# A decoder layer on eight cores: the decay's chain set ahead of and between the first two chunks, constants written by GpSimd

**Profile.** The page is one execution under the profiler, slowest core; times in us unless marked ns, Lnnn a source line. Parts: engine busy times, 40 slices in busy tenths (PEclk is TensorE's granted clock), DMA queues, the critical chain, the costliest instruction groups (busy, mean ns, idle before and its releaser), DMA issues.

```text
span 296.6 us, 4254 instructions; the slowest of 8 cores (294.0 to 296.6 us)
## 1 busy us (share of the span) xinstructions
PE 280.9 (95%) x1403; PEld 223.0 (75%) x1411; DVE 271.4 (91%) x414; ACT 237.5 (80%) x446; POOL 51.9 (17%) x44
## 2 busy tenths in 40 slices
PE   6778899999999999999899999999999998989996
PEld 2456677777777878777688888888888876768885
DVE  2489799999999999998999989989999998999992
ACT  3389699779779788995999998987987786867840
POOL 1041016415235145050002101101101000000000
PEclk9979799999999999999999999999999999999999
DMA  6999999999969888989889999999987963899101
GB/s 156 275 352 338 348 328 345 333 341 323 325 233 283 257 299 281 284 302 296 313 233 303 335 344 336 350 348 317 305 291 272 301 225 133 276 296 323 66 0 35
DMA packets 13414, 82.30 MB, mean 277 GB/s; under 512 B 1744, under 2 KB 2256, under 8 KB 3920
## 3 DMA queue, kind: packets, MB, share of 16 engines
q1 hardware_dynamic: 13392, 82.03, 83.9%
HBM read 81.76 MB, written 0.26 MB: 277 GB/s over the span
## 4 chain that ended last, share of the span: by engine, by line
PE 61%; DVE 27%; DMA 4%; issue 3%; ACT 3%; SPq 1%; DVEq 0%; ACTq 0%
DVE w_low L593 17%; PE ps_proj L120 11%; PE ps_proj L122 11%; PE ps_proj L121 10%; PE ps_out L120 5%; PE ps_out L121 5%; PE ps_out L122 5%; PE ps_turn L1069 4%; DMA raw<-in_v 4%; PE ps_score L1169 2%; PE ps_y L1180 2%; PE ps_y L1129 2%; ACT w_high L316 2%; PE ps_side L1069 1%; PE ps_score L1119 1%
## 5 line engine op out<-in xcount | busy, mean ns | idle before, releaser
L593 DVE TENSOR_TENSOR w_low<-raw,w_high 128x1024 fp32r<-128x1024 f32 x150 | 191.0, 1316 | 8.3 <-ACT w_high L316 8.1
L316 ACT ACTIVATE w_high<-raw 128x1024 fp32r<-128x1024 f32 x150 | 149.6, 1062 | 10.8 <-DMA raw<-in_k 3.6
L120 PE MATMUL ps_proj<-w_high,xt_high 128*128 128x512 f32 x152 | 67.1, 441 | 5.6 <-DVE w_low L593 3.3
L122 PE MATMUL ps_proj<-w_high,xt_low 128*128 128x512 f32 x152 | 61.3, 403 | 0.0
L121 PE MATMUL ps_proj<-w_low,xt_high 128*128 128x512 f32 x152 | 61.3, 403 | 0.0
L120 PEld LDWEIGHTS ps_proj<-w_high,xt_high 128*128 128x128 f32 x152 | 29.6, 195 | 16.0 <-DVE w_low L593 6.3
L122 PEld LDWEIGHTS ps_proj<-w_high,xt_low 128*128 128x128 f32 x152 | 29.7, 195 | 6.9
L121 PEld LDWEIGHTS ps_proj<-w_low,xt_high 128*128 128x128 f32 x152 | 29.7, 195 | 6.8 <-issue 1.7
L120 PE MATMUL ps_out<-w_high,left_high 128*128 128x512 f32 x76 | 32.3, 425 | 1.3 <-DVE left_low L753 0.9
L121 PE MATMUL ps_out<-w_low,left_high 128*128 128x512 f32 x76 | 30.1, 395 | 0.0
L122 PE MATMUL ps_out<-w_high,left_low 128*128 128x512 f32 x76 | 30.0, 395 | 0.0
(11 more groups left out here) (196 smaller groups left out, 412.4 us busy)
## 6 DMA issues: line engine op xcount, KB each, us to landing
raw<-in_gu SPq DMA_DIRECT2D x10, 1024.0 KB, 5.7
raw<-in_q SPq DMA_DIRECT2D x8, 1024.0 KB, 14.7
raw<-in_gate SPq DMA_DIRECT2D x8, 1024.0 KB, 13.7
raw<-in_o SPq DMA_DIRECT2D x8, 1024.0 KB, 8.2
raw<-in_xk SPq DMA_DIRECT2D x8, 1024.0 KB, 6.5
raw<-in_xv SPq DMA_DIRECT2D x8, 1024.0 KB, 7.2
raw<-in_xq SPq DMA_DIRECT2D x8, 1024.0 KB, 8.3
raw<-in_xo SPq DMA_DIRECT2D x8, 1024.0 KB, 7.4
```

The lines of the kernel that those rows point to most:

```text
L120: pe.matmul(out, lh, rh, start=first, stop=False)
L122: return pe.matmul(out, ll, rh, start=False, stop=last)
L316: act.activation(w_high[:, c % SPLIT, half(h), :], raw[:, c % RAW, half(h), :], ACT.Copy).then_inc(act_high, 1)
L593: dve.tensor_tensor(w_low[:, c % SPLIT, half(h), :], raw[:, c % RAW, half(h), :], w_high[:, c % SPLIT, half(h), :].bitcast(F32), ALU.subtr ...
```

**Timings so far.**

| What | Value |
|---|---|
| Time, median of 3 runs | 298.13 us |
| The profiled execution's own time | 298.39 us |
| Its span on the slowest core (spans of all: 294.0 to 296.6 us) | 296.6 us |
| PE (TensorE matmul) busy | 280.9 us (95%) |
| DVE (VectorE) busy | 271.4 us (91%) |
| ACT (ScalarE) busy | 237.5 us (80%) |
| POOL (GpSimd) busy | 51.9 us (17%) |
| Loaded from memory | 81.76 MB, 277 GB/s over the span |
| Highs, L316: 150 activations | 149.6 us, 1062 ns each |
| Lows, L593: 150 subtractions | 191.0 us, 1316 ns each |

**Reference program.**

```python
x = x + linear_attention(layernorm(x))     # 32 heads of 128, 8 key/value heads, one chunk of 128 tokens
x = x + cross_attention(layernorm(x), ctx) # 32 heads, position bias and mask
x = x + moe(layernorm(x))                  # 16 experts, top 2, and a shared one

# linear_attention(h), the part that the change touches:
q, k = rope(h @ Wq.T), rope(h @ Wk.T);  v = h @ Wv.T
dt = softplus(h @ Win.T + dt_bias)         # tokens x 32 heads
g = dt * -exp(A_log_bias)
G = cumsum(g, axis=tokens)
decay = where(causal, exp(G[i] - G[j]), 0)
y = ((q @ k.T) * decay) @ (v * dt)
y = y / rms(y) * gnorm_w * silu(h @ Wg.T);  return y @ Wo.T
```

**Patch.** The chain moves ahead in every engine's program. The weights of the dt product, Win, are loaded right behind x, and a small tile `rates` with dt_bias and A_log behind them. TensorE multiplies by Win ahead of chunk k0, with six matmuls on zeros in between; the highs and lows of k0 stand behind the start of the softplus on ScalarE and VectorE; the running sum's matmul stands between k0 and v0, the pieces on VectorE between the lows of v0 and q0, and their transpose ahead of q0's matmuls. The decay of group 0 is exponentiated ahead of the gate's tanh and not behind the third chunk's highs, and the turn of k0 stands behind the first gate chunk. The load of the identity and the constants' `upto` and `causal` are gone: GpSimd writes the identity (as f32 and as bf16), the triangle and the mask with affine_select. The cosines are loaded once per pair of halves and read twice.

```diff
@@ -99,7 +99,7 @@
 
 
 COLUMNS = {}
-for _name, _width in (("cos", P), ("sin", P), ("upto", P), ("causal", P), ("pick", NH), ("dt_bias", NH), ("A_log", NH),
+for _name, _width in (("cos", P // 2), ("sin", P), ("pick", NH),
                       ("gnorm", 1), ("ln_w", KT)):
     _start = sum(w.stop - w.start for w in COLUMNS.values())
     COLUMNS[_name] = slice(_start, _start + _width)
...
@@ -110,6 +110,10 @@
     return tile.rearrange("p (h d) -> p h d", h=HPG)
 
 
+def half_heads(tile):
+    return tile.rearrange("p (s d) -> p s d", s=2 * HPG)
+
+
 def per_head(column):
     return column.unsqueeze(2).broadcast_to([P, HPG, P])
 
...
@@ -275,7 +282,8 @@
     @block.sync
     def _(sp):
         sp.dma_start(x_res[:, :], d["x"]).then_inc(ld_x, 16)
-        sp.dma_start(ident[:, :], d["ident"]).then_inc(ld_ident, 16)
+        sp.dma_start(win_raw[:, :, :], d["win"]).then_inc(ld_win, 16)
+        sp.dma_start(rates[:, :], d["rates"]).then_inc(ld_rates, 16)
         for c, (kind, g) in enumerate(ORDER):
             if c >= RAW:
 
...
@@ -283,7 +291,6 @@
             if c == 0:
                 sp.dma_start(raw[:, 0, half(0), :], d[kind][g][:, half(0), :]).then_inc(ld_first, 16)
                 sp.dma_start(raw[:, 0, half(1), :], d[kind][g][:, half(1), :]).then_inc(ld_raw[0], 16)
-                sp.dma_start(win_raw[:, :, :], d["win"]).then_inc(ld_win, 16)
             else:
                 sp.dma_start(raw[:, c % RAW, :, :], d[kind][g]).then_inc(ld_raw[c % RAW], 16)
             if c == 1:
...
@@ -465,31 +472,30 @@
 
         load_sqrt()
         deviations(0)
-        high(0, (0,))
-        turn_tokens(0)
-        high(0, (1,))
         act.wait_ge(ld_win, 16)
         act.activation(win[:, :, 0, :], win_raw[:, :, :], ACT.Copy).then_inc(act_win, 1)
+        turn_tokens(0)
+        act.wait_ge(ld_rates, 16)
+        act.activation(minus_a[:, :], a_log, ACT.Exp).then_inc(act_dt, 1)
+        act.wait_ge(dve_softplus, 1)
+        act.activation(dt_e[:, :], dt_e[:, :], ACT.Exp).then_inc(act_dt, 1)
+        high(0)
+        act.wait_ge(act_dt, 2)
+        act.activation(dt_e[:, :], dt_e[:, :], ACT.Ln, bias=1.0).then_inc(act_dt, 1)
+        act.wait_ge(dve_softplus, 3)
+        act.activation(ln_dt[:, :], ln_dt[:, :], ACT.Ln).then_inc(act_dt, 1)
         position = 0
         high_due(position)
-        act.wait_ge(ld_const, 16)
-        act.activation(minus_a[:, :], col("A_log"), ACT.Exp).then_inc(act_dt, 1)
         high_due(position + 1)
-
-        act.wait_ge(dve_softplus, 1)
-        act.activation(dt_e[:, :], dt_e[:, :], ACT.Exp).then_inc(act_dt, 1)
-        act.wait_ge(act_dt, 2)
-        act.activation(dt_e[:, :], dt_e[:, :], ACT.Ln, bias=1.0).then_inc(act_dt, 1)
         position += 2
 
         for g in range(NG):
             if g == 0:
                 high_due(position)
-                act.wait_ge(dve_softplus, 3)
-                act.activation(ln_dt[:, :], ln_dt[:, :], ACT.Ln).then_inc(act_dt, 1)
-            if g in (0, 2):
-                store_v(g // 2)
-                store_k_turned(g // 2)
+                store_v(0)
+            if g == 2:
+                store_v(1)
+                store_k_turned(1)
             if g >= 1:
                 high_due(position)
             if g >= 2:
...
@@ -497,13 +503,12 @@
             if g >= 1:
                 square_y(g - 1)
             high_due(position + 1)
-            if g >= 1:
-                exp_decay(g)
+            if g == 0:
+                store_k_turned(0)
+            exp_decay(g)
             gate_tanh(g)
             store_q_turned(g)
             high_due(position + 2)
-            if g == 0:
-                exp_decay(0)
             position += 3
             if g == 3:
                 act.wait_ge(ld_ctx, 16)
...
@@ -653,7 +658,8 @@
                 dve.wait_ge(pe_tq if kind == "q" else pe_tk, g)
             tile = bank(kind, g)
             straight, crossed = summands[kind]
-            dve.tensor_tensor(heads(straight), heads(tile), col("cos").unsqueeze(1).broadcast_to([P, HPG, P]), ALU.mult)
+            dve.tensor_tensor(half_heads(straight), half_heads(tile), col("cos").unsqueeze(1).broadcast_to([P, 2 * HPG, P // 2]),
+                              ALU.mult)
             swapped = tile.rearrange("p (h t d) -> p h t d", h=HPG, t=2)
             sides = crossed.rearrange("p (h t d) -> p h t d", h=HPG, t=2)
             signed = col("sin").rearrange("p (t d) -> p t d", t=2)
...
@@ -777,33 +783,27 @@
         dve.memset(eps[:, :], EPS).then_inc(eps_ready, 1)
         dve.wait_ge(ld_x, 16)
         normalise(0)
-        low(0, 0)
-        low_tokens(0)
-        low(0, 1)
         dve.wait_ge(act_win, 1)
         dve.tensor_tensor(win[:, :, 1, :], win_raw[:, :, :], win[:, :, 0, :].bitcast(F32), ALU.subtract).then_inc(dve_win, 1)
-
-        position = 0
-        low_due(position)
-        dve.wait_ge(ld_const, 16)
-        rope("k", 0)
+        low_tokens(0)
+
+        dve.wait_ge(ld_rates, 16)
         dve.wait_ge(pe_dt, 1)
-        then(dve.tensor_tensor(dt_z[:, :], ps_decay[:, 0:NH], col("dt_bias"), ALU.add))
+        then(dve.tensor_tensor(dt_z[:, :], ps_decay[:, 0:NH], dt_bias, ALU.add))
         then(dve.tensor_tensor(dt_z[:, :], dt_z[:, :], ps_decay[:, NH:2 * NH], ALU.add))
         dve.scalar_tensor_tensor(out=dt_e[:, :], in0=dt_z[:, :], scalar=-1.0, in1=dt_z[:, :], op0=ALU.mult,
                                  op1=ALU.min).then_inc(dve_softplus, 1)
-        low_due(position + 1)
+        low(0)
         dve.wait_ge(act_dt, 3)
         then(dve.scalar_tensor_tensor(out=dt[:, :], in0=dt_z[:, :], scalar=0.0, in1=dt_e[:, :], op0=ALU.max, op1=ALU.add))
         dve.scalar_tensor_tensor(out=dt_g[:, :], in0=dt[:, :], scalar=-1.0, in1=minus_a[:, :], op0=ALU.mult,
                                  op1=ALU.mult).then_inc(dve_softplus, 1)
         dve.tensor_scalar(ln_dt[:, :], dt[:, :], LN_FLOOR, None, ALU.max).then_inc(dve_softplus, 1)
-        position += 2
 
         def cumulate():
 
             dve.wait_ge(pe_cum, 1)
-            dve.wait_ge(pool_const, 2)
+            dve.wait_ge(pool_const, 3)
             left = ps_score[:, 0:NH]
             for i in range(3):
                 then(dve.tensor_copy(piece[:, i, :], left))
...
@@ -814,17 +814,25 @@
                 if i < 2:
                     dve.wait_ge(dve_rest, i + 1)
             wide.then_inc(dve_dt, 1)
-            dve.tensor_scalar(half_gnorm[:, :], col("gnorm"), 0.5, None, ALU.mult).then_inc(dve_dt, 1)
             dve.wait_ge(act_dt, 4)
             dve.tensor_tensor(bias[:, :], ln_dt[:, :], ps_score[:, 0:NH], ALU.subtract).then_inc(dve_dt, 1)
+
+        position = 0
+        low_due(position)
+        cumulate()
+        low_due(position + 1)
+        dve.wait_ge(ld_const, 16)
+        rope("k", 0)
+        dve.wait_ge(pe_pieces, 1)
+        dve.tensor_copy(cum3[:, :], ps_y[0:3 * NH, 0:P]).then_inc(cum_ready, 1)
+        dve.tensor_scalar(half_gnorm[:, :], col("gnorm"), 0.5, None, ALU.mult).then_inc(dve_dt, 1)
+        position += 2
 
         for g in range(NG):
             if g >= 1:
                 apply_decay(g - 1)
             low_due(position)
             rope("q", g)
-            if g == 0:
-                cumulate()
             if g == 1:
                 rope("k", 1)
             if g >= 2:
...
@@ -832,9 +840,6 @@
             if g >= 1:
                 apply_gate(g - 1)
             low_due(position + 1)
-            if g == 0:
-                dve.wait_ge(pe_pieces, 1)
-                dve.tensor_copy(cum3[:, :], ps_y[0:3 * NH, 0:P]).then_inc(cum_ready, 1)
             low_due(position + 2, 0)
             make_gate(g)
             low_due(position + 2, 1)
...
@@ -958,12 +963,20 @@
                                bar[:, :].unsqueeze(1).broadcast_to([P, HPG, P]), ALU.add).then_inc(pool_bar, 1)
 
         pool.memset(zeros[:, :], 0.0).then_inc(pool_const, 1)
+        pool.wait_ge(pool_const, 1)
+
+        pool.affine_select(ident[:, :], zeros[:, 0:P], pattern=[[1, P]], compare_op=ALU.not_equal, fill=1.0,
+                           channel_multiplier=-1).then_inc(pool_const, 1)
         pool.memset(pieces[:, :], 0.0).then_inc(pool_const, 1)
         pool.memset(minus_half[:, :], -0.5).then_inc(pool_const, 1)
-        pool.wait_ge(ld_ident, 16)
-        pool.tensor_copy(ident_b[:, :], ident[:, :]).then_inc(pool_const, 1)
+        pool.affine_select(ident_b[:, :], zeros[:, 0:P], pattern=[[1, P]], compare_op=ALU.not_equal, fill=1.0,
+                           channel_multiplier=-1).then_inc(pool_const, 1)
+
+        pool.affine_select(upto[:, :], zeros[:, 0:P], pattern=[[-1, P]], compare_op=ALU.is_gt, fill=1.0,
+                           channel_multiplier=1).then_inc(pool_const, 1)
+        pool.affine_select(causal[:, :, :], zeros[:, :].rearrange("p (h s) -> p h s", h=HPG), pattern=[[0, HPG], [1, P]],
+                           compare_op=ALU.is_ge, fill=NEG, channel_multiplier=-1).then_inc(pool_const, 1)
         pool.wait_ge(ld_const, 16)
```

(43 more changed lines are left out.)

**After the run.** New time over old: 1.0031, so close to no change.

The changed kernel takes 299.16 us (median; the runs compared lie between 298.37 and 299.43) against 297.92 us before: a ratio of 1.0031 (95% interval 1.0020 to 1.0041), 0.9 us slower by that ratio, where 2.2 us less was forecast. In some executions one or both dies run at a lower clock; they are left out of every comparison of times here, and one experiment has a single execution left for that reason.

What follows compares the result with a forecast made beforehand. VectorE bounds the start, with TensorE nearly full behind it: 2.0 + 1.0 + 1.1 - 0.5 - 0.7 = 2.9 us at the low of 36.20, three quarters reaching the end (2.2 us), so 295.9 us, range 294.2 to 298.0.

Steps and rivals of the forecast that it cites:

- gain of 2.2 us: Whole kernel: three quarters of 2.9 us gained at the low of 36.20 reach the end, giving 295.9 us.
- moving the dt chain takes about 3 us off VectorE's full stretch: VectorE's early row of lows: 2.0 us of dt operations and 1.0 us of piece copy leave it.
- the dt operations: VectorE: three operations from 19.54 to 20.95 (1.41 us) and three of about 0.18 us move away, 2.0 us in all.
- a piece copy that had met GpSimd's sum: VectorE: running sum's piece copy, overlapping GpSimd's rope addition, took 1.18 us against 0.18 us; moving it ahead saves 1.0 us.
- The first low of the first value chunk: VectorE, value chunk 0: ScalarE's added earlier work puts this low 0.5 us later than 15.58.
- 1.1 of VectorE's 1.70 us wait before the 13th low: VectorE before the low of 36.20: TensorE need not wait for pieces, ScalarE gets the turned query earlier, 1.1 us saved.
- 0.7 us goes for new waits: VectorE's next lows must wait for ScalarE's highs, which need their loads: 0.7 us lost.
- three quarters of a lead at 36 us reach the end: Behind 36.20, TensorE is nearly full too (9.60 of 10.00 us), so of 2.9 us only 2.2 us arrive.
- the other side: Value chunk 0 split 3 us later and TensorE's clock falling in gaps: 299.2 us; slower by over 0.2% had chance 0.11.
- the 0.23 MB less to load: Loads: the 224 KB less to load was counted as nothing.

**Why the prediction was wrong.**

**The main cause of the slower time is a twelfth instruction fetch during the last store.** The slowest core was 1.0 us ahead of before when VectorE split its last half chunk, and still ended 0.8 us later, because 4.0 us and not 2.1 us passed between the issue of its last store and its end. Six more matmuls on zeros (each with a weight load) and one more wait made TensorE's program longer. Its instructions come in 16 KB packets through the same DMA engines as the data; before there were eleven in the span, after the change twelve. On four of the eight profiled cores the twelfth fell into the store of the result, and these ended 3.1 to 4.0 us after its issue; the other four, where it was over before the issue, ended after 2.1 us as before. As the time is that of the slowest core, one such core is enough. With the old kernel and nothing but 14 instructions added for TensorE the ratio was 1.0032 (1.0021 to 1.0043), the same as the change's 1.0031. The changed kernel with nothing but 21 instructions fewer for TensorE had no late store on any core; its one comparable run took 297.68 us, beside 297.92 to 298.90 of before. The changed kernel with VectorE waiting for GpSimd's sum stood at 1.0016 (1.0006 to 1.0027), and the same with 21 instructions fewer for TensorE at 0.9950 (0.9933 to 0.9968), again without a late store; in the profiled executions about two thirds of that gain lie behind the last store's issue. So without the late store there would have been no loss, but no gain of 2.2 us either: what the forecast lacks beyond it is the wait judged below. The prediction had no term for the program's length; it stopped adding at 36 us and took the rest as given. The Trainium skill, DMA: Bandwidth & Descriptors, section "Queues, rings and completion order", says that each DMA engine takes turns among its queues by whole packets. The same page, section "Why a DMA increments its semaphore by 16 and not by 1", says that a transfer has landed only when the increments of all its engines are in. The trace fits both: a 16 KB packet of 0.95 us in the store, eight data packets that start as it ends, 31 of 32 completion writes in time, and the last 1.7 us behind them.

**That moving the dt chain takes about 3 us off VectorE's full stretch: right up to the 9th low**, the first half of the fifth weight chunk. It was to start earlier, and did, from 29.14 to 26.93 us at the median core and from 29.67 to 27.03 us on the slowest. For the slowest core 2.5 us was forecast at this point, and it is 2.6 us. Of the terms, 2.0 us for the dt operations and 1.0 us for a piece copy that had met GpSimd's sum (1.18 us, now 0.17 us) stand. The first low of the first value chunk was to be 0.5 us late and came at 16.14 instead of 15.58 us.

**That 1.1 of VectorE's 1.70 us wait before the 13th low (the first half of the seventh chunk) would be saved: this is the step of the sum that failed.** The wait became 3.45 us, and so the 13th low came 1.1 us earlier on the slowest core, not 2.9 us. The forecast saw that TensorE no longer waits for pieces, and priced GpSimd's sum only by what it costs VectorE. It did not ask what now stands beside that sum. Before, small operations with waits between them followed the first query's rotation, and GpSimd came in at once (1.30 us). Now four lows follow directly; they read two operands from SBUF, and the sum took 5.58 us: started at 27.19, it ended 1.1 us after the last of the four (27.03 to 31.65). TensorE, which transposes the query chunk, ScalarE, which copies it, and VectorE waited in turn. When VectorE was made to wait for the sum, this took 1.28 us, VectorE's later wait fell to 0.48 us on core 0, and the 13th low came 0.8 us earlier at the median core. The Trainium skill, SBUF — State Buffer, section "Who interferes with whom", says that a VectorE instruction with two SBUF inputs contends with a GpSimd instruction that reads SBUF, and that the order of issue decides who waits. The trace agrees: the sum, issued 0.16 us after the first of the lows, took 5.58 us, and issued ahead of them 1.28 us. Here it was shut out not by one low but by the row of four.

**That 0.7 us goes for new waits: right in kind, its size not shown.** In the changed kernel the wait for GpSimd's sum covers them. With VectorE waiting for the sum, the load of the second query chunk and ScalarE's row of table load, exponents and tanh are the next limit. Then they held ScalarE's copy of the turned query back to 33.91 us on the latest core, though TensorE's turn had begun at 31.48.

**That three quarters of a lead at 36 us reach the end: wrong, all of it does.** From the 13th low to the last it is 250.8 us before and 250.9 us after, on the slowest cores. There was only little to pass on: 1.1 us less on the slowest core, 0.4 us more on the median one.

**That the other side would come through a value chunk split 3 us later and a fallen clock (299.2 us):** that the time was met is luck, for the way was another. The value chunk's first low was 0.6 us later on the slowest core, 0.9 us at the median, not 3 us. TensorE's granted clock in the first 28 us was 1.00 on four cores, the slowest among them, and fell on the other four, on cores 0 and 5 to 0.50 from 8 to 16 us; but these two had their 13th low at 34.98 and 34.97 us, no later than the slowest core's 35.10. Whether the 0.23 MB less to load matter was not tried apart.

**What to carry to other kernels.**

Compare the instruction queue's packet count before and after an edit: when an engine's program grows past a fetch, ask where that fetch falls, for in the last microseconds it can delay the store on which the time hangs. When a chain is taken out from behind a GpSimd operation, look at what now stands beside it: a row of VectorE operations with two SBUF operands shuts it out, and if others wait for it, a deliberate wait of VectorE can be cheaper. A lead is counted only at the point from which both traces run alike.

**What the runs showed of the hardware that was not expected.**

The instruction packets of 16 KB come every 16 to 30 us or so from about 35 us on, and 14 instructions at TensorE's start changed what happens 290 us later. The edge is not sharp: in both kernels with 12 fewer than the changed one four cores had eleven packets and four twelve, with 21 fewer all had eleven.

GpSimd's sum was mostly shut out for the whole row of four lows (5.58 us on all eight cores of the changed kernel), but on core 2 of the kernel with 21 instructions fewer it took 3.33 us, and on core 6 of the one with 12 fewer 3.34 us. There it had come in beside the third low, which took 2.2 and 2.3 us instead of 1.2, and the fourth started 1.1 us late.

The eight matmuls on zeros at TensorE's very start bought nothing that shows: without them, and without two of the later six, the 13th low was at 34.8 to 35.4 us, with them at 34.5 to 35.5 us.
